# The decay multiply of the attention scores: one vector instruction of 1024 columns, or two of 512

## The chip, the cores and the metric

The kernel runs on all 8 cores of one Trainium2 chip, one copy of the same program per core, each on its own half of one sequence. The metric is the device time of the slowest core in microseconds (us). Work is done by TensorE (PE in the profile, its weight loads PEld), VectorE (DVE), ScalarE (ACT), and by DMA queues that GpSimd (POOL) and SyncE (SP) start.

## The reference, cut to what matters

One layer: layer norm, a linear attention with decay, a residual, layer norm, a mixture of seven routed experts and a shared one, a residual. The change is in the attention, per head and per block of 256 tokens:

```python
q, k, v = split(silu(hidden @ qkv_w.T))              # 32 heads of 64
def step(state, blk):                                # 8 blocks of 256 tokens
    qi, ki, vi = blk
    aw = einsum('bhid,bhjd->bhij', qi, ki) * dd      # scores times decay, 256 x 256 per head
    intra = einsum('bhij,bhjd->bhid', aw, vi)
    inter = einsum('bhid,bhde->bhie', qi * qd_, state)
    new_state = state * bd_ + einsum('bhsd,bhse->bhde', ki * kd_, vi)
    return (new_state, intra + inter)
```

## The kernel before

Each core computes 1024 tokens of output, which are four blocks of 256. The second core of a pair also computes keys and values of the 1024 tokens before its own, for the state that these leave behind; the first runs the same program on zeros.

The program is written out in order, per engine. `Prog.add` appends an instruction to its engine's list with the instructions that it depends on, and `finalize` turns these into semaphore waits ahead of it (`wait_ge`) and an increment on every instruction that another engine, or a later DVE or ACT instruction, depends on. A wait is left out where the engine has already waited for as high a count of the same semaphore. No engine's order is ever changed by a scheduler: what is listed first is issued first.

Layer norm and transposes come first (`stage_A`). Then a loop over four groups `g` of eight heads: key and value projections (`project`, matmuls at L368), transposes (L383), the state from the earlier tokens (L526 to L557), more transposes, and the query projections. After these comes the inner stage that the change touches: for each of four head pairs `c` and four blocks `blk`, which makes 64 blocks in all,

- `emit_aw` (L586): four score matmuls at L595 into PSUM, two per head (`hs` is the head of the pair, `cj` the half of the keys). Head 0 writes columns 0 to 511, head 1 columns 512 to 1023, of `PA` or `PD` in turn. It is called for block 0 ahead of the loop, and for `blk + 1` inside it, before the matmuls of `blk`.
- `ev` (L639): DVE multiplies the 1024 columns with the decay table `ddT` and writes them as bf16 to `awT`, which has two halves used in turn.
- On TensorE, for head 0 and then for head 1: two matmuls at L653 that read that head's 512 columns of `awT`, and one at L664 that adds the state's part. All six depend on `ev` or come behind it in TensorE's order; the output goes to `PC` or `PE` in turn.
- ACT copies the result out (L673). Two matmuls at L679 and L685 into the same PSUM tensor wait for that copy; they make the block's contribution to the state.
- DVE scales the state (L693, which waits for nothing late) and adds the contribution (L697, which waits for L685). ACT casts the state to bf16 (L702), which the L664 of the next block reads. In the last block of a head pair there is only a one-column copy (L708).
- At the start of each head pair ACT makes `ddT` (L612, L616), and DVE makes `qqd` in four instructions (L622) ahead of the first `ev`.

DVE's order is then L693, L697, the next block's L639, and so on: the next multiply stands behind L697, which waits for TensorE. After the last block TensorE goes on with the next group's projections, and after the fourth group with the residual, the gate, the output projection, the second layer norm, the router and the eight experts.

Of the kernel before, what the change touches and what calls it, by code (L numbers as in the profile page):

```python
# [8 lines left out]
ALU = mybir.AluOpType  # L9
# [184 lines left out]
def build_nc():  # L194
# [48 lines left out]
    p = Prog()  # L243
# [63 lines left out]
    ddT = sb_b("ddT", [128, 2048], BF16)  # L307
    awT = sb_b("awT", [128, 2048], BF16)
# [6 lines left out]
    for dst, src, key in [(ident_f, ident_f_h, "identf"), (ident_b, ident_b_h, "identb"),  # L315
# [15 lines left out]
              deps=p.rdep("onesrf", "gbS") + p.wdep("PC"))  # L331
    p.note_w(i, "PC")
    i2 = p.add("vector", lambda v: v.tensor_copy(gb_bc[:, :], PC[:, 0:7]),
               deps=p.rdep("PC") + p.wdep("gb_bc"))
# [138 lines left out]
    for g in range(4):  # L473
        i = p.add("sync", lambda s, g=g: s.dma_start(
            out=qdFg[:, :], in_=qdF_hh[:, g * 1024:(g + 1) * 1024]),
            deps=p.wdep("qdFg"))
# [4 lines left out]
            deps=p.wdep("kdTg"))  # L481
# [33 lines left out]
        for tc in range(8):  # L515
# [3 lines left out]
                deps=p.rdep("ktm", "kdTg") + p.wdep(("kkd", tc)))  # L519
# [4 lines left out]
                  deps=p.wdep("S", ("Sc", 0), ("Sc", 1), ("Sc", 2), ("Sc", 3)))  # L524
        p.note_w(i, "S", ("Sc", 0), ("Sc", 1), ("Sc", 2), ("Sc", 3))
        for c in range(4):  # L526
            ghp = g * 4 + c
            for pb in range(4):
# [5 lines left out]
                    deps=p.rdep("ktm", "vtm") + p.wdep("PC"))  # L534
# [10 lines left out]
                    deps=p.rdep("bdv") + p.wdep(("Sc", c)))  # L545
# [4 lines left out]
                    deps=(mm2,) + p.wdep(("Sc", c)))  # L550
# [4 lines left out]
                deps=p.rdep(("Sc", c)) + p.wdep(("Sbf", c)))  # L555
# [18 lines left out]
        for tc in range(8):  # L574
# [3 lines left out]
                deps=p.rdep("ktm", "kdTg") + p.wdep(("kkd", tc)))  # L578
# [7 lines left out]
        def emit_aw(c, blk):  # L586
            par = (c * 4 + blk) % 2
            AWP, awk = (PA, "PA") if par == 0 else (PD, "PD")
            awm = []
            for hs in range(2):  # L590
                for cj in range(2):
                    b0 = hs * 64
                    tp = (64, 0) if hs == 1 else None
                    i = p.add("tensor", lambda t, c=c, blk=blk, hs=hs, cj=cj, b0=b0,
                              tp=tp, AWP=AWP: t.matmul(  # L595
                        AWP[:, hs * 512 + cj * 256:hs * 512 + (cj + 1) * 256],
                        k_fm[b0:b0 + 64, c * 1024 + blk * 256 + cj * 128:
                             c * 1024 + blk * 256 + (cj + 1) * 128],
                        q_fm[b0:b0 + 64, c * 1024 + blk * 256:c * 1024 + (blk + 1) * 256],
                        start=True, stop=True, tile_position=tp),  # L600
                        deps=(p.rdep(("kf", g, c), ("vmain", g, c)) + p.wdep(awk))
                             if (hs == 0 and cj == 0) else ())
                    awm.append(i)
            p.note_r(awm[-1], ("kf", g, c), ("vmain", g, c))
            p.note_w(awm[-1], awk)
            return awm[-1]

        for c in range(4):
            ghp = g * 4 + c
            hA, hB = 2 * ghp, 2 * ghp + 1  # L610
            do = (c % 2) * 1024
            dA = p.add("scalar", lambda s, sl=neg_slope[hA], do=do: s.activation(  # L612
                ddT[:, do:do + 512], Darg[:, :], AF.Exp, scale=sl),
                deps=p.rdep("Darg") + p.wdep(("ddT", c % 2)))
            p.note_w(dA, ("ddT", c % 2))
            dB = p.add("scalar", lambda s, sl=neg_slope[hB], do=do: s.activation(  # L616
                ddT[:, do + 512:do + 1024], Darg[:, :], AF.Exp, scale=sl),
                deps=p.wdep(("ddT", c % 2)))
            p.note_w(dB, ("ddT", c % 2))
            qq = []  # L620
            for i4 in range(4):
# [4 lines left out]
                    deps=p.rdep(("vmain", g, c), "qdFg") +  # L626
# [5 lines left out]
            aw_last = emit_aw(c, 0)  # L632
            for blk in range(4):
                par = (c * 4 + blk) % 2
                AWP, awk = (PA, "PA") if par == 0 else (PD, "PD")
                IOP, iok = (PC, "PC") if par == 0 else (PE_, "PE")
                sbase = 256 if par == 0 else 512
                ao = par * 1024
                ev = p.add("vector", lambda v, AWP=AWP, ao=ao, do=do: v.tensor_tensor(  # L639
                    awT[:, ao:ao + 1024], AWP[:, :], ddT[:, do:do + 1024], ALU.mult),  # L640
                    deps=(aw_last, dA, dB) + p.wdep(("awT", par)))
                p.note_r(ev, awk)
                p.note_r(ev, ("ddT", c % 2))
                p.note_w(ev, ("awT", par))
                if blk < 3:
                    aw_last = emit_aw(c, blk + 1)
                last_io = None
                for hs in range(2):
                    b0 = hs * 64
                    tpc = (0, 64) if hs == 1 else None  # L650
                    for cj in range(2):
                        i = p.add("tensor", lambda t, c=c, blk=blk, hs=hs, cj=cj, b0=b0,
                                  tpc=tpc, IOP=IOP, ao=ao: t.matmul(  # L653
                            IOP[b0:b0 + 64, 0:256],
                            v_tm[:, (2 * blk + cj) * 512 + c * 128 + b0:
                                 (2 * blk + cj) * 512 + c * 128 + b0 + 64],
                            awT[:, ao + hs * 512 + cj * 256:ao + hs * 512 + (cj + 1) * 256],
                            start=(cj == 0), stop=False, tile_position=tpc),
                            deps=(ev,) + ((p.rdep("vtm") + p.wdep(iok))
                                          if (hs == 0 and cj == 0) else ()))  # L660
                        last_io = i
                    tpi = (64, 64) if hs == 1 else None
                    i = p.add("tensor", lambda t, c=c, blk=blk, hs=hs, b0=b0, tpi=tpi,
                              IOP=IOP, do=do: t.matmul(  # L664
                        IOP[b0:b0 + 64, 0:256],
                        S_bf[b0:b0 + 64, c * 128 + b0:c * 128 + b0 + 64],
                        qqd[b0:b0 + 64, do + blk * 256:do + (blk + 1) * 256],
                        start=False, stop=True, tile_position=tpi),
                        deps=p.rdep(("Sbf", c), ("qqd", c % 2)))
                    last_io = i  # L670
# [5 lines left out]
                    deps=(last_io,) + p.wdep("R3a"))  # L676
# [7 lines left out]
                    deps=p.rdep("ktm", "vtm") + p.wdep(iok))  # L684
# [48 lines left out]
    for tc in range(8):  # L733
# [3 lines left out]
            deps=p.wdep(("xs", k)))  # L737
        p.note_w(ld, ("xs", k))
        for q4 in range(4):
            tids = []  # L740
            for j in range(4):
# [4 lines left out]
                    deps=((ld,) + p.rdep("identf") + p.wdep("PC")) if j == 0 else ())  # L746
# [7 lines left out]
                deps=(tids[-1],) + p.wdep(*[("acc", q4 * 4 + j) for j in range(4)]))  # L754
# [5 lines left out]
    for mc in range(16):  # L760
        sq = p.add("scalar", lambda s, mc=mc: s.activation(
            tmpxb[:, :], R3[:, mc * 1024:(mc + 1) * 1024], AF.Square),
            deps=p.rdep("R3a") + p.wdep("tmpxb"))
# [3 lines left out]
        for hh in range(2):  # L767
# [4 lines left out]
                deps=(sq,) + ((p.rdep("onesb") + p.wdep("PA")) if mc == 0 and hh == 0 else ()))  # L772
# [4 lines left out]
              deps=p.rdep("PA", "epsc") + p.wdep("row1"))  # L777
# [3 lines left out]
              deps=p.rdep("row1") + p.wdep("row0"))  # L781
    p.note_w(i, "row0")
    for hh in range(2):
# [3 lines left out]
            deps=p.rdep("row0", "onesrf") + (p.wdep("PA") if hh == 0 else ()))  # L787
    p.note_w(i, "PA")
    i2 = p.add("vector", lambda v: v.tensor_copy(bc1[:, :], PA[:, :]),
               deps=(i,) + p.wdep("bc1"))  # L790
# [3 lines left out]
    for mc in range(16):  # L794
# [4 lines left out]
                   deps=p.rdep(pkey) + p.wdep("bcB"))  # L799
# [5 lines left out]
            deps=(sg,) + p.rdep(("sqd", mc)) + p.wdep("R3a") + p.rdep("R3a"))  # L805
# [5 lines left out]
            deps=(v3,) + p.rdep("nwP"))  # L811
# [6 lines left out]
    for mc in range(16):  # L818
# [3 lines left out]
        ev = p.add("vector", lambda v, P=P_t, mc=mc: v.tensor_tensor(  # L822
            acc[:, mc * 1024:(mc + 1) * 1024], acc[:, mc * 1024:(mc + 1) * 1024],
            P[:, :], ALU.add),
            deps=p.rdep(pkey, ("acc", mc)) + p.wdep(("acc", mc)))
# [5 lines left out]
    for pass_i, (func, dst_row) in enumerate([(AF.Square, 2), (AF.Identity, 1)]):  # L831
        for mc in range(16):
# [3 lines left out]
                deps=acc_all + p.wdep(sqk) + p.rdep(("acc", mc)))  # L836
            p.note_r(cv, ("acc", mc))
            p.note_w(cv, sqk)
            for hh in range(2):
# [4 lines left out]
                    deps=(cv,) + (p.wdep("PA") if mc == 0 and hh == 0 else ()))  # L844
# [5 lines left out]
            deps=p.rdep("PA") + p.wdep(f"rowL{dst_row}"))  # L850
# [4 lines left out]
              deps=p.rdep("rowL1") + p.wdep("rowL3"))  # L855
# [3 lines left out]
              deps=p.rdep("rowL2", "rowL3") + p.wdep("rowL4"))  # L859
# [3 lines left out]
              deps=p.rdep("rowL4", "epsc") + p.wdep("rowL3s"))  # L863
    p.note_w(i, "rowL3s")
    i = p.add("vector", lambda v: v.reciprocal(rowb[0:1, 0:1024], rowb[32:33, 1024:2048]),
              deps=p.rdep("rowL3s") + p.wdep("rowL0"))
# [4 lines left out]
        deps=p.rdep("rowL0", "rowL1") + p.wdep("rowL32"))  # L871
    p.note_w(i, "rowL32")
    for src_row, dst, dkey in [(0, bc1, "bc1"), (32, bcB, "bcB")]:
        for hh in range(2):
# [3 lines left out]
                deps=p.rdep(f"rowL{src_row}", "onesrf") + (p.wdep("PA") if hh == 0 else ()))  # L878
# [3 lines left out]
                   deps=(i,) + p.wdep(dkey))  # L882
        p.note_r(i2, "PA")
        p.note_w(i2, dkey)
    for mc in range(16):
# [3 lines left out]
            deps=p.rdep(("acc", mc), "bc1") + p.wdep("R1"))  # L889
# [5 lines left out]
            deps=(m1,) + p.rdep("bcB"))  # L895
# [5 lines left out]
    for kc in range(16):  # L901
        for hh in range(2):
# [4 lines left out]
                deps=(p.rdep(("ln2", kc)) + ((p.rdep("wrS") + p.wdep("PD"))  # L907
                      if kc == 0 and hh == 0 else ())) if hh == 0 else ())
# [4 lines left out]
              deps=p.rdep("PD", "brS") + p.wdep("rowG", "rowL0", "rowL1", "rowL2",  # L913
                                               "rowL3", "rowL3s", "rowL4", "row0", "row1",
                                               "rowL32"))
    p.note_r(i, "PD")
    p.note_w(i, "rowG")
    for tc in range(8):
        tg = p.add("tensor", lambda t, tc=tc: t.transpose(
            PC[:, 0:7], rowb[0:7, tc * 128:(tc + 1) * 128], ident_f[0:7, 0:7]),  # L920
            deps=p.rdep("rowG", "identf") + p.wdep("PC"))
        p.note_w(tg, "PC")
        ge = p.add("vector", lambda v: v.tensor_copy(routb[:, 0:7], PC[:, 0:7]),
                   deps=(tg,) + p.wdep("rt"))
# [4 lines left out]
                   deps=(ge,) + p.rdep("gb_bc"))  # L929
# [7 lines left out]
            deps=(e1,))  # L937
# [27 lines left out]
            deps=(pr2,) + p.wdep("PC"))  # L965
# [3 lines left out]
            deps=(tp_,) + p.wdep("probsTb"))  # L969
# [215 lines left out]
```

How the kernel before makes its waits and increments, by code:

```python
        def emit(eng_obj, e):  # L122
# [21 lines left out]
                    if rank >= 1:  # L144
                        key = (e, sub)
                        v = 16 * rank
                        if v > need.get(key, -1):
                            need[key] = v
                    dma_k += 1
                for (de, sub), v in sorted(need.items(), key=lambda x: (str(x[0][0]), -1 if x[0][1] is None else x[0][1], x[1])):
                    sh = sems[de][sub] if sub is not None else sems[de]
                    kk = (de, sub)
                    if v > last_wait.get(kk, 0):
                        eng_obj.wait_ge(sh, v)
                        last_wait[kk] = v
                inst = self.ops[i][1](eng_obj)
                if e in self.DMA_ENG:
                    sub, v = inc_info[i]
                    inst.then_inc(sems[e][sub], 16)
                elif marked[i]:
                    inst.then_inc(sems[e], 1)
            if e == "sync":
                for sub in range(NSUB):
                    tot = 0
                    k = 0
                    for i in eng_ops[e]:
                        if k % NSUB == sub:
                            tot = inc_info[i][1]
                        k += 1
                    if tot:
                        eng_obj.wait_ge(sems[e][sub], tot)
```

## Time and profile before

| what | us |
|---|---|
| median of the runs shown (2 runs: 4584.68 and 4809.08) | 4696.88 |
| the profiled execution | 4587.46 |
| span of its slowest core, core 0 | 4585.9 |
| spans of the other cores | 4573.8 to 4585.2 |
| TensorE busy, share of the span | 85% |
| DVE busy | 18% |
| ACT busy | 13% |

[...] The profile's page gives the busy time of each engine, the span in 40 slices, and the chain of work that ended last, followed back from the last instruction. An engine's idle time counts only where that chain runs through it.

### The profile page before, as it was taken

The page shows a single profiled execution, that of the slowest core. Times are in us where ns is not written, and L with a number is a line of the kernel's source. Part 1 is how long each engine was busy: PE and PEld are TensorE (multiplying, and loading weights), DVE is VectorE, ACT ScalarE, POOL GpSimd, SP SyncE. Part 2 cuts the span into 40 slices and gives each one's busy share as a digit, 9 for nine tenths or more (in the row PEclk, how much of TensorE's full clock was granted, in tenths as well). Part 3 has the DMA queues.
Part 4 walks back from the last instruction along what each step waited for, and adds up shares of the span by engine and source line. Part 5 has one row for each costly group of instructions (what it writes and reads, how often), then busy time and mean ns, then how long its engine had stood idle before and what let it go on. Part 6 is the DMA issues. An engine that isn't in the chain of part 4 may idle for free.

```text
span 4585.9 us, 43423 instructions; the slowest of 8 cores (4573.8 to 4585.9 us)
## 1 busy us (share of the span) xinstructions
PE 3903.7 (85%) x17686; PEld 1757.7 (38%) x18010; DVE 812.3 (18%) x1277; ACT 594.7 (13%) x691; POOL 249.9 (5%) x477
## 2 busy tenths in 40 slices
PE   1476967768658965999999999999999999999996
PEld 1232423324223412444444444444444444444443
DVE  3213031221322132011010010010110110110012
ACT  3311111011111031100100100100100100100100
POOL 0000000000000000000000000000000000000000
PEclk9986967769658967999999999999999999999997
DMA  3211111111113402444444444444444444444443
GB/s 106 74 28 28 31 25 28 24 46 33 19 55 56 74 9 42 74 74 75 77 72 76 74 74 74 74 74 74 77 71 74 77 72 77 74 74 78 74 69 96
DMA packets 75329, 284.47 MB, mean 62 GB/s; under 512 B 9814, under 2 KB 9975, under 8 KB 71038
## 3 DMA queue, kind: packets, MB, share of 16 engines
q0 software_dynamic: 67216, 243.39, 31.6%
q1 hardware_dynamic: 7918, 38.29, 2.4%
q8 instruction: 146, 2.39, 0.2%
q14 instruction: 49, 0.40, 0.0%
HBM read 516.55 MB, written 8.39 MB: 114 GB/s over the span
## 4 chain that ended last, share of the span: by engine, by line
PE 83%; DVE 8%; issue 4%; ACT 3%; DMA 1%; DVEq 0%; ACTq 0%; SPq 0%; POOLq 0%
PE PD L368 28%; PE PE L368 27%; PE PD L1040 10%; PE PE L1040 9%; PE PT L383 2%; DVE awT L639 2%; PE PE L653 1%; PE PC L653 1%; PE PC L743 1%; DVE statc L405 1%; PE PC L1076 1%; ACT R L447 1%; ACT R L673 1%; PE PE L664 0%; PE PC L664 0%
## 5 line engine op out<-in xcount | busy, mean ns | idle before, releaser
L368 PE MATMUL PD<-R,ring 128*128 128x512 bf16 x5772 | 1311.7, 383 | 26.3 <-ACT R L997 10.8
L368 PE MATMUL PE<-R,ring 128*128 128x512 bf16 x5762 | 1296.4, 380 | 9.6 <-ACT R L997 1.3
L368 PEld LDWEIGHTS PD<-R,ring 128*128 128x128 bf16 x5888 | 579.8, 99 | 736.0 <-issue 61.2
L368 PEld LDWEIGHTS PE<-R,ring 128*128 128x128 bf16 x5888 | 577.1, 98 | 700.4 <-issue 10.6
L1040 PE MATMUL PD<-R,ring 128*128 128x512 bf16 x2008 | 461.9, 386 | 30.0 <-DVE R L1024 21.0
L1040 PE MATMUL PE<-R,ring 128*128 128x512 bf16 x2006 | 449.5, 379 | 2.5 <-issue 0.5
L1017 DVE TENSOR_TENSOR R<-R 128x1024 bf16<-128x1024 bf16 x128 | 88.6, 692 | 1621.5 <-ACT R L1010 1621.5
L1040 PEld LDWEIGHTS PD<-R,ring 128*128 128x128 bf16 x2048 | 201.7, 99 | 283.0 <-issue 54.2
L1040 PEld LDWEIGHTS PE<-R,ring 128*128 128x128 bf16 x2048 | 199.5, 98 | 243.7 <-issue 5.5
L997 ACT ACTIVATE R<-PD,bupP 128x1024 bf16<-128x1024 f32 x56 | 62.3, 1113 | 1048.7 <-PE PD L368 925.4
L383 PE MATMUL PT<-ident_b,R 128*128 128x128 bf16 x256 | 32.4, 307 | 139.4 <-ACT R L447 124.3
L1054 DVE TENSOR_TENSOR acc<-acc,PD 128x1024 f32<-128x1024 f32 x56 | 68.4, 1221 | 347.9 <-PE PD L1040 335.6
L1054 DVE TENSOR_TENSOR acc<-acc,PE 128x1024 f32<-128x1024 f32 x56 | 68.4, 1221 | 318.0 <-PE PE L1040 318.0
L1010 ACT ACTIVATE R<-PD,bgtP 128x1024 bf16<-128x1024 f32 x56 | 62.4, 1113 | 327.8 <-PE PD L368 327.8
L997 ACT ACTIVATE R<-PE,bupP 128x1024 bf16<-128x1024 f32 x56 | 62.3, 1113 | 325.3 <-PE PE L368 325.3
L1010 ACT ACTIVATE R<-PE,bgtP 128x1024 bf16<-128x1024 f32 x56 | 62.4, 1113 | 323.5 <-PE PE L368 317.4
L344 POOL DMA_DIRECT2D ring<-i_wdn x112 | 59.1, 528 | 751.2 <-PE PE L1040 346.0
L344 POOL DMA_DIRECT2D ring<-i_wup x112 | 59.3, 529 | 723.7 <-PE PD L368 320.7
L344 POOL DMA_DIRECT2D ring<-i_wgt x112 | 59.1, 528 | 725.1 <-PE PE L368 412.5
L653 PE MATMUL PC<-awT,v_tm 128*64 128x256 bf16 x128 | 39.5, 412 | 61.3 <-DVE awT L639 61.3
L383 PEld LDWEIGHTS PT<-ident_b,R 128*128 128x128 bf16 x256 | 24.8, 138 | 146.8 <-issue 146.8
L653 PE MATMUL PE<-awT,v_tm 128*64 128x256 bf16 x128 | 39.7, 414 | 47.2 <-DVE awT L639 47.2
(168 smaller groups left out, 1601.7 us busy)
## 6 DMA issues: line engine op xcount, KB each, us to landing
ring<-i_wup POOLq DMA_DIRECT2D x112, 512.0 KB, 5.0
ring<-i_wgt POOLq DMA_DIRECT2D x112, 512.0 KB, 5.0
ring<-i_wdn POOLq DMA_DIRECT2D x112, 512.0 KB, 5.0
xstage<-i_xm SPq DMA_DIRECT2D x16, 1024.0 KB, 4.7
ring<-i_wk POOLq DMA_DIRECT2D x16, 512.0 KB, 5.0
xstage<-i_xp SPq DMA_DIRECT2D x8, 1024.0 KB, 5.1
ring<-i_wv POOLq DMA_DIRECT2D x16, 512.0 KB, 5.0
ring<-i_wq POOLq DMA_DIRECT2D x16, 512.0 KB, 5.0
```

Source lines behind the costliest of these rows:

```text
L344: i = p.add("gpsimd", lambda g, d=ring[s], so=src_ap: g.dma_start(out=d[:, :], in_=so), deps=p.wdep(key))
L368: t.matmul(P[:, hh * 512:(hh + 1) * 512], sl[:, kc * 128:(kc + 1) * 128], rb[:, kc * 1024 + hh * 512:kc * 1024 + (hh + 1) * 512], start=st ...
L383: ti = p.add("tensor", lambda t, j=j, c0=c0: t.transpose(PT[:, j * 128:(j + 1) * 128], src[:, c0:c0 + 128], ident[:, :]), deps=(p.wdep("PT ...
L405: i = p.add("vector", lambda v, k=k, so=so: v.reduce_sum(statc[:, so:so + 1], xstage[k][:, :], axis=mybir.AxisListType.X), deps=p.rdep(("x ...
L447: i = p.add("scalar", lambda s, k=k, so=so, lo=lo: s.activation(R3[:, lo:lo + 2048], xstage[k][:, :], AF.Identity, bias=statc[:, so + 8:so ...
L639: ev = p.add("vector", lambda v, AWP=AWP, ao=ao, do=do: v.tensor_tensor(awT[:, ao:ao + 1024], AWP[:, :], ddT[:, do:do + 1024], ALU.mult), ...
L653: tpc=tpc, IOP=IOP, ao=ao: t.matmul(IOP[b0:b0 + 64, 0:256], v_tm[:, (2 * blk + cj) * 512 + c * 128 + b0: (2 * blk + cj) * 512 + c * 128 + ...
L997: ev = p.add("scalar", lambda s, P=P_t, mc=mc, bup_col=bup_col: s.activation(R2[:, mc * 1024:(mc + 1) * 1024], P[:, :], AF.Identity, bias= ...
L1010: sv = p.add("scalar", lambda s, P=P_t, mc=mc, bgt_col=bgt_col: s.activation(R3[:, mc * 1024:(mc + 1) * 1024], P[:, :], AF.Silu, bias=bgtP ...
L1017: gv = p.add("vector", lambda v, mc=mc: v.tensor_tensor(R3[:, mc * 1024:(mc + 1) * 1024], R3[:, mc * 1024:(mc + 1) * 1024], R2[:, mc * 102 ...
L1040: t.matmul(P[:, hh * 512:(hh + 1) * 512], sl[:, kc * 128:(kc + 1) * 128], R3[:, kc * 1024 + hh * 512:kc * 1024 + (hh + 1) * 512], start=(k ...
L1054: av = p.add("vector", lambda v, P=P_t, mc=mc: v.tensor_tensor(acc[:, mc * 1024:(mc + 1) * 1024], acc[:, mc * 1024:(mc + 1) * 1024], P[:, ...
```

## The change

`emit_aw` returns two instructions in place of one: the second score matmul of head 0 and the second of head 1. The multiply becomes two DVE instructions of 512 columns, one per head. The first depends on head 0's score matmuls, the second on head 1's; both depend on the decay table as before, and the first alone carries the waits for `awT` to be free. The L653 matmuls of head `hs` depend on half `hs`. Nothing else is moved; the same columns are multiplied and the same matmuls follow in the same order.

```diff
-            return awm[-1]
+            return (awm[1], awm[3])
...
-                ev = p.add("vector", lambda v, AWP=AWP, ao=ao, do=do: v.tensor_tensor(
-                    awT[:, ao:ao + 1024], AWP[:, :], ddT[:, do:do + 1024], ALU.mult),
-                    deps=(aw_last, dA, dB) + p.wdep(("awT", par)))
-                p.note_r(ev, awk)
-                p.note_r(ev, ("ddT", c % 2))
-                p.note_w(ev, ("awT", par))
+                evh = []
+                for hs in range(2):
+                    e_ = p.add("vector", lambda v, AWP=AWP, ao=ao, do=do, hs=hs: v.tensor_tensor(
+                        awT[:, ao + hs * 512:ao + (hs + 1) * 512],
+                        AWP[:, hs * 512:(hs + 1) * 512],
+                        ddT[:, do + hs * 512:do + (hs + 1) * 512], ALU.mult),
+                        deps=(aw_last[hs], dA, dB) + (p.wdep(("awT", par)) if hs == 0 else ()))
+                    p.note_r(e_, awk)
+                    p.note_r(e_, ("ddT", c % 2))
+                    evh.append(e_)
+                p.note_w(evh[-1], ("awT", par))
...
-                            deps=(ev,) + ((p.rdep("vtm") + p.wdep(iok))
+                            deps=(evh[hs],) + ((p.rdep("vtm") + p.wdep(iok))
                                           if (hs == 0 and cj == 0) else ()))
```

## Rows read from the trace of the kernel before

**Rows 1.** The page: busy us of the engines; clock granted in 40 slices

```profile
PE 3903.7 (85%) x17686; PEld 1757.7 (38%) x18010; DVE 812.3 (18%) x1277; ACT 594.7 (13%) x691; POOL 249.9 (5%) x477
...
PEclk9986967769658967999999999999999999999997
```

**Rows 2.** The page: the chain that ended last, shares of the span

```profile
PE 83%; DVE 8%; issue 4%; ACT 3%; DMA 1%; DVEq 0%; ACTq 0%; SPq 0%; POOLq 0%
PE PD L368 28%; PE PE L368 27%; PE PD L1040 10%; PE PE L1040 9%; PE PT L383 2%; DVE awT L639 2%; PE PE L653 1%; PE PC L653 1%; PE PC L743 1%; DVE statc L405 1%; PE PC L1076 1%; ACT R L447 1%; ACT R L673 1%; PE PE L664 0%; PE PC L664 0%
```

**Rows 3.** Line L639: durations (min/median/max); who waited for it (us, times)

```profile
L639 DVE TENSOR_TENSOR awT<-PA,ddT x32: 1217/1218/1225, 387.3 to 1274.8; 128x1024 bf16<-128x1024 f32 x32
L639 DVE TENSOR_TENSOR awT<-PD,ddT x32: 1217/1218/1218, 391.8 to 1279.4; 128x1024 bf16<-128x1024 f32 x32
...
  PE PC L653: 61.3, 32
  PE PE L653: 47.2, 32
```

**Rows 4.** Timeline of one block, start and length in us

```profile
391.75 1.22 DVE L639 TENSOR_TENSOR awT<-PD,ddT 128x1024 bf16<-128x1024 f32 x1
391.93 0.31 ACT L702 ACTIVATE S_bf<-S_sb 128x128 bf16<-128x128 f32 x1 [1.07 <-DVE S_sb L697]
392.88 0.28 DVE L693 TENSOR_SCALAR S_sb<-S_sb,bdv 128x128 f32<-128x128 f32 x1
...
393.11 0.61 PE L653 MATMUL PE<-awT,v_tm 128*64 128x256 bf16 x2 [1.20 <-DVE awT L639]
...
393.65 0.42 PE L664 MATMUL PE<-qqd,S_bf 64*64 64x256 bf16 x1
...
394.00 0.63 PE L653 MATMUL PE<-awT,v_tm 128*64 128x256 bf16 x2
...
394.56 0.42 PE L664 MATMUL PE<-qqd,S_bf 64*64 64x256 bf16 x1
395.07 0.38 ACT L673 ACTIVATE R<-PE 128x256 bf16<-128x256 f32 x1 [2.84 <-PE PE L664]
...
395.60 0.27 PE L679 MATMUL PE<-v_tm,k_tm 128*128 128x128 bf16 x1 [0.62 <-ACT R L673]
...
396.15 0.29 DVE L697 TENSOR_TENSOR S_sb<-S_sb,PE 128x128 f32<-128x128 f32 x1 [2.99 <-PE PE L685]
396.36 1.22 DVE L639 TENSOR_TENSOR awT<-PA,ddT 128x1024 bf16<-128x1024 f32 x1
```

**Rows 5.** Groups of instructions, shapes apart: busy us, mean ns; idle before

```profile
L750 DVE COPY acc<-PC 128x512 f32<-128x512 f32 x32 | 22.1, 691 | 44.2 <-PE PC L743 44.2
L575 DVE TENSOR_TENSOR k_tm<-k_tm,kdTg 128x512 bf16<-128x512 bf16 x32 | 22.1, 691 | 3.3 <-DVE k_tm L575 0.5
```

**Rows 6.** Timeline where one head pair follows another

```profile
405.29 0.63 ACT L616 ACTIVATE ddT<-Darg 128x512 bf16<-128x512 f32 x1
...
405.38 1.42 DVE L622 TENSOR_TENSOR qqd<-q_fm,qdFg 128x256 bf16<-128x256 bf16 x4
405.53 0.64 PE L595 MATMUL PD<-q_fm,k_fm 64*128 64x256 bf16 x4
406.71 1.22 DVE L639 TENSOR_TENSOR awT<-PA,ddT 128x1024 bf16<-128x1024 f32 x1
```

**Rows 7.** Chain of waits at the end of the first group's stage

```profile
464.21 0.22 issue
464.43 5.71 PE PD L368 x19
```

**Rows 8.** Stretches: length, busy us of each engine, PEclk, DMA share, GB/s

```profile
405.00:420.00 15.00, 8.80 (x42) 2.95 (x40) 6.06 (x13) 2.60 (x7) 0.00 (x0) 0.50 0.00 0
465.00:480.00 15.00, 14.95 (x65) 6.53 (x65) 0.00 (x0) 2.56 (x3) 0.00 (x0) 0.92 0.00 1
```

**Rows 9.** Timeline: the first block of the first group

```profile
388.67 0.45 PE L653 MATMUL PC<-awT,v_tm 128*64 128x256 bf16 x2 [4.78 <-DVE awT L639]
```

## Prediction

> **What bounds the kernel now.** I read the page's busy times first: TensorE has something in flight for 85% of the span, DVE for 18%, ACT for 13% [rows 1]. The chain that ended last says the same with weights: 83% of the span lies on TensorE, and most of that is dense matmuls at L368 and L1040, which the change does not touch. But 8% lies on DVE, and the multiply at L639 has 2% of the span to itself [rows 2]. So there is a stretch in which DVE, with little to do overall, is what TensorE stands still for. The group of L639 shows how much: 64 instructions of 1.218 us, and TensorE waited for them 64 times, 61.3 + 47.2 = 108.5 us, 1.70 us a block in the mean [rows 3]. That 108.5 us (2.4% of the span) is the most that any edit of this wait alone could give.
>
> The timeline of one block shows the loop, with no slack in it [rows 4]. The multiply runs from 391.75 to 392.97; the first L653 starts at 393.11, 0.14 us after its end. TensorE needs 0.89 us for head 0 (393.11 to 394.00, where head 1's L653 starts), and with head 1 it is done shortly before ACT starts the copy at 395.07. The copy releases L679 at 395.60, this releases DVE's L697 at 396.15, and behind it in DVE's order stands the next multiply, at 396.36. One turn is 396.36 - 391.75 = 4.61 us. Each part waits for the part before it, so what is cut from the wait shortens the turn, as long as no other wait ends later.
>
> Over one stretch of this stage TensorE is busy 8.80 of 15 us at a granted clock of 0.50, which is the 1.2 GHz level; in the dense projections after it the clock is back up, 0.92 in the mean of the first 15 us [rows 8].
>
> **The change, part by part.**
>
> *The first half releases head 0 earlier.* Head 0's L653 reads 512 of the 1024 columns, and now waits for a multiply of 512. No row shows this very instruction with 512 columns. Two DVE rows have 512 columns and a similar form, a copy from PSUM and a bf16 product in SBUF: both 691 ns [rows 5]. The bounds: below, half of the whole, 609 ns, as if an instruction had no fixed part; above, the whole 1218 ns, as if it were all fixed. Far apart, but the two rows of the right width agree to the nanosecond, so I take 691. Head 0 starts 1.218 - 0.691 = 0.527 us earlier: with the same 0.14 us to the release, at 391.75 + 0.69 + 0.14 = 392.58 in place of 393.11.
>
> *The second half ends later than the whole did, and is covered.* L693 starts at 392.88, 0.09 us before the multiply ahead of it ends [rows 4], so neighbours on DVE overlap a little. The second half then starts 0.60 us after the first and ends at 1.29 us, 0.07 later than the whole did before; with no overlap it would end at 1.38. Head 1's L653 can start at 391.75 + 1.29 + 0.14 = 393.18 (393.27 without overlap). TensorE comes to it after head 0's work, at 392.58 + 0.89 = 393.47. The cover is head 0's three matmuls, with 0.29 us to spare (0.20 without overlap). If that cover were gone, the change would lose: head 1 would start 0.07 to 0.16 us later than the data came before. As it is, the second half costs nothing. L693 starts 0.07 us later, and nothing wants it before L697 at 396.15.
>
> *One more wait on TensorE per block,* ahead of head 1's L653. Queued behind it are head 1's matmuls, and ACT's copy waits for these. It is satisfied by the time it is reached. What a satisfied wait costs can be bounded: head 0's L664 has one ahead of it (for the new cast of the state), head 1's has none, and they start 0.54 us (393.65 - 393.11) and 0.56 us (394.56 - 394.00) after their pairs of L653 [rows 4]. So I take zero; the upper bound is a full release of 0.14 us, 64 x 0.14 = 9.0 us in all.
>
> *One more increment, on the second score matmul, and new waits on DVE.* Score matmuls of a block are issued during the block before and are long done, so their increment is hidden behind that block. In blocks 1 to 3 DVE has waited for L685, which is later in TensorE's order than the scores, so no wait is added. In block 0 of a head pair the scores end at 405.53 + 0.64 = 406.17 and the decay table at 405.92, while DVE is busy with L622 until the multiply at 406.71 [rows 6]; both halves find their data there.
>
> *What is late next.* The earlier L664 needs the state's bf16 cast: L702 ends at 391.93 + 0.31 = 392.24, and L664 moves from 393.65 to 393.12 [rows 4]. The spare is 0.74 us after a release of 0.14. TensorE itself waits 1.20 us in this block, the shortest kind; 0.67 of it stays. So in none of the 64 blocks does the wait vanish before the whole 0.527 us is taken. After the stage the next group's matmuls start 0.22 us behind L685 with no transfer to wait for [rows 7], and TensorE carries the gain on to the end.
>
> The sum: 64 x (1.218 - 0.691) = 33.7 us. Against the profiled execution's own time, 4587.46 us (span 4585.9 and 1.6 around it), that is 4553.8; from 4587.46 - 39.0 = 4548.5 (a half of 609 ns) to 4587.46 - 33.7 + 9.0 = 4562.8 (the new wait at its full price). The shown median of 4696.88 is the middle of one run that agrees with the profiled one (4584.68) and a disturbed one (4809.08); my number is for undisturbed runs and is 0.7% under 4584.68.
>
> **The rivals.**
>
> *A: half an instruction costs more than 691 ns,* or a small new wait eats part. For it: no row has a product of PSUM and SBUF at 512 columns. Against: the two rows of 691. Midway to the upper bound, (0.691 + 1.218) / 2 = 0.95 us, the gain is 0.27 x 64 = 17 us: 4570. At the bound there is no gain: 4587.
>
> *B: slower, because head 0 is in effect released by the second half.* Place: TensorE's wait ahead of head 0. Price: two instructions of 691 end to end are 1.382, 0.164 more than one of 1.218, so 64 x 0.164 = 10.5 us: 4598 (with the overlap 0.07 x 64 = 4.5: 4592). It decides from the point where head 0's release comes more than 1.218 us after the first half's start. Against it: L653 starts at 393.11 while L693, issued behind the multiply, still runs until 393.16 [rows 4], so a release does not wait for the following DVE instruction. The Trainium skill, "VectorE: DVE Perf Modes", section "The DRAIN you can't avoid", says that a DVE operation's successor starts only once the pipeline is empty, and the same page's errata section that many small tiles pay a fixed cost each; both speak against splitting. The trace agrees on the fixed cost (twice 691 is more than 1218), and not on the strict order (0.09 us of overlap).
>
> *C: TensorE's clock goes up in the stage.* The same work in a turn of 4.08 us in place of 4.61 makes it 59% x 4.61 / 4.08 = 66% busy. At the higher level a pair of L653 takes 0.45 us [rows 9] against 0.61 [rows 4], 0.16 less; two such pairs, two L664 at half that, and L679 with L685 at half a pair's columns give 0.32 + 0.16 + 0.08 = 0.56 us a block, 36 us more: 4518. If every matmul on the turn (0.89 + 0.91 for the heads, some 0.4 for L679 and L685) took half, it would be 1.1 x 64 = 70 more: 4483. Against it: the clock stays at 0.50 with 59% busy, and the rise comes in a stretch with 14.95 of 15 us busy [rows 8]. The Trainium skill, "TensorE: Matmul & The Clock Gate", section "What's actually happening", says that the engine is throttled by default and that activity releases it; by that rule a denser stage could cross over. No row shows this stage at 66%.
>
> **How the numbers follow.** The forecast, its own range 4548 to 4563: 0.72. A: 0.12. B: 0.09. C: 0.07. Two undisturbed times of the same kernel here differ by 3 us, and the cores of one execution by 12 (4584.68 beside 4587.46, and the spans), so I add some 10 us at each side and reach into A: 4538 to 4577 leaves out C, B and the dearer part of A. About 2% (92 us) is what a measurement of this kernel can tell from no change. The forecast, A and B are within it; only C at its upper bound (70 + 34 = 104 us) is past it, 0.03. Slower by 92 us would take 1.43 us a block, longer than the whole multiply; nothing here has that price: 0.02. The rest, 0.95, is within 2%.
>
> **What would show it.** Right: two L639 rows of about 0.69 us, the second starting 0.60 after the first; the first L653 0.14 us behind the first half; head 1's L653 still 0.89 us behind head 0's; a turn of 4.08 us; TensorE's wait for L639 down from 108.5 to about 75 us; clock 0.50. Wrong: halves clearly over 0.7 us (A); head 0 starting behind the second half (B); a granted clock above 0.50 in the stage (C); or head 1's L653 named as waiting for the second half, which would mean that the cover is too short.

## The result, and the profile after

The changed kernel is faster by 0.7%: the ratio of its time to that of the kernel before, on the same chips, is 0.993 with a 95% interval of 0.991 to 0.995. The profiled execution took 4553.64 us (span 4552.1) against 4587.46 (span 4585.9), 33.8 us less. The median of the 11 runs is 4560.93, of 10 runs of before 4808.37; some executions of either kernel are disturbed (up to 5086 and 5208 us; in the former the cores of one die had a granted clock of 0.81, those of the other 0.91), and the ratio is taken over the others.

The multiply's line, now L641, with 128 instructions: name, then durations in ns (min/median/max), first and last start; below, who waited for it (us in total, times). The kernel after:

```profile
L641 DVE TENSOR_TENSOR awT<-PA,ddT x64: 678/681/693, 385.2 to 1243.0; 128x512 bf16<-128x512 f32 x64
L641 DVE TENSOR_TENSOR awT<-PD,ddT x64: 678/682/684, 388.9 to 1247.1; 128x512 bf16<-128x512 f32 x64
...
  PE PC L658: 44.4, 32
  PE PE L658: 30.1, 32
```

Against [rows 3]: a half takes 0.682 us where the whole took 1.218, and TensorE's 64 waits fell from 108.5 to 74.5 us. That is 34.0 us, and the span fell by 33.8. The whole gain of this pair of executions is in these rows.

One block of the kernel after, in order of time (start, length; L658, L669, L678, L698 and L702 are the former L653, L664, L673, L693 and L697):

```profile
406.58 1.28 DVE L641 TENSOR_TENSOR awT<-PD,ddT 128x512 bf16<-128x512 f32 x2
...
407.41 0.60 PE L658 MATMUL PE<-awT,v_tm 128*64 128x256 bf16 x2 [0.67 <-DVE awT L641]
407.78 0.27 DVE L698 TENSOR_SCALAR S_sb<-S_sb,bdv 128x128 f32<-128x128 f32 x1
...
407.94 0.42 PE L669 MATMUL PE<-qqd,S_bf 64*64 64x256 bf16 x1
...
408.29 0.63 PE L658 MATMUL PE<-awT,v_tm 128*64 128x256 bf16 x2
...
408.85 0.42 PE L669 MATMUL PE<-qqd,S_bf 64*64 64x256 bf16 x1
409.37 0.38 ACT L678 ACTIVATE R<-PE 128x256 bf16<-128x256 f32 x1 [2.31 <-PE PE L669]
...
410.45 0.29 DVE L702 TENSOR_TENSOR S_sb<-S_sb,PE 128x128 f32<-128x128 f32 x1 [2.40 <-PE PE L690]
...
410.65 1.28 DVE L641 TENSOR_TENSOR awT<-PA,ddT 128x512 bf16<-128x512 f32 x2
```

Set beside [rows 4]: the two halves together take 1.28 us, 0.06 longer than the whole. Head 0's first matmul starts 407.41 - 406.58 = 0.83 us after the first half's start, where it was 393.11 - 391.75 = 1.36. Its wait is 0.67 us, and was 1.20. Head 1's matmuls stand 0.88 us behind head 0's, as before, with no wait put down to the second half. The turn is 410.65 - 406.58 = 4.07 us, and was 4.61.

One stretch of the stage (length, busy us of PE, PEld, DVE, ACT, POOL, granted clock, DMA share, GB/s):

```profile
405.00:420.00 15.00, 9.34 (x43) 3.09 (x42) 6.32 (x17) 3.61 (x9) 0.00 (x0) 0.50 0.00 0
```

TensorE is busy 62% of this stretch, after 59% [rows 8], and the clock is 0.50 as before. The stretch reaches into the next head pair, whose first products (L622) start at 418.60. Over the one turn shown above TensorE is busy 2.78 of 4.07 us, 68%; over the turn of [rows 4] it was 2.78 of 4.61, 60%.

### The profile page after: what moved, and what is told of

Same layout as the page of the kernel before. It is cut to its first block, busy times and chain, and to the rows that moved or that the text cites. A ratio compares the mean times of both kernels' runs of the same rounds, so it can differ in the third digit from the quotient of the medians.

```text
span 4552.1 us, 43567 instructions; the slowest of 8 cores (4543.9 to 4552.1 us)
## 1 busy us (share of the span) xinstructions
PE 3906.3 (86%) x17686; PEld 1758.2 (39%) x18010; DVE 816.1 (18%) x1341; ACT 594.7 (13%) x691; POOL 250.0 (5%) x477
## 4 chain that ended last, share of the span: by engine, by line
PE 84%; DVE 7%; issue 4%; ACT 3%; DMA 1%; DVEq 0%; ACTq 0%; SPq 0%; POOL 0%; POOLq 0%
PE PD L368 28%; PE PE L368 27%; PE PD L1045 10%; PE PE L1045 10%; PE PT L383 2%; DVE awT L641 1%; PE PE L658 1%; PE PC L658 1%; PE PC L748 1%; DVE statc L405 1%; PE PC L1081 1%; ACT R L447 1%; ACT R L678 1%; PE PE L669 0%; DVE xstage L1091 0%
## 5 line engine op out<-in xcount | busy, mean ns | idle before, releaser
L1029 DVE TENSOR_TENSOR R<-R,bc 128x1024 bf16<-128x1024 bf16 x112 | 77.5, 692 | 12.0 <-DVE R L1022 0.5
L658 PE MATMUL PC<-awT,v_tm 128*64 128x256 bf16 x128 | 38.7, 404 | 44.4 <-DVE awT L641 44.4
```

The lines of the kernel that those rows point to most:

```text
L658: tpc=tpc, IOP=IOP, ao=ao: t.matmul(IOP[b0:b0 + 64, 0:256], v_tm[:, (2 * blk + cj) * 512 + c * 128 + b0: (2 * blk + cj) * 512 + c * 128 + ...
L1029: last = p.add("vector", lambda v, mc=mc: v.tensor_tensor(R3[:, mc * 1024:(mc + 1) * 1024], R3[:, mc * 1024:(mc + 1) * 1024], bc1[:, :], A ...
```

## The experiments

All are compared with the kernel before on the same chip. The theory, T: head 0 is released 0.53 us earlier in each of 64 blocks, on a loop of waits without slack. Rivals: the gain comes from the split as such; it is too small to be told from none; the loop has other limits.

**The changed kernel again.** No edit.

> The changed kernel itself, once more, beside the kernel before on the same chip. Theory T (the gain is the earlier release of head 0, 64 blocks of 0.53 us): 34 us less than before, ratio 0.9926, and the interval lies wholly below 1, because undisturbed times of one kernel scatter by a few us and not by 2%. Rival N (33 us is within what a measurement cannot tell from no change): an interval that holds 1.

Ratio 0.9932 (0.9912 to 0.9951). The interval lies below 1. Rival N falls.

**Both heads wait for the second half.**

```diff
-                            deps=(evh[hs],) + ((p.rdep("vtm") + p.wdep(iok))
+                            deps=(evh[1],) + ((p.rdep("vtm") + p.wdep(iok))
```

> The multiply is split in two as in the changed kernel, but both heads' matmuls wait for the second half. T: nothing is released earlier and the second half ends 0.06 to 0.07 us later than the whole did, so the turn is 4.67 us and the kernel is 4 us slower than before (about 4592 beside 4587.5, ratio 1.001), 38 us slower than the changed one. Rival S (the split itself gives the gain, for example because two short instructions run faster or free the scores' tensor sooner): about 4554, as the changed kernel.

Ratio 1.0023 (1.0009 to 1.0037): slower than before by 4 to 17 us, and slower than the changed kernel. Rival S falls: the two short instructions gain nothing, they cost a little. Who waited for the multiply, and one turn, on core 0 (span 4588.2 us; the slowest core had 4610.7, with the same waits, 63.5 and 49.2):

```profile
  PE PC L658: 63.5, 32
  PE PE L658: 49.2, 32
```

```profile
394.69 1.29 DVE L641 TENSOR_TENSOR awT<-PA,ddT 128x512 bf16<-128x512 f32 x2
...
396.13 0.61 PE L658 MATMUL PC<-awT,v_tm 128*64 128x256 bf16 x2 [1.46 <-DVE awT L641]
...
399.38 1.28 DVE L641 TENSOR_TENSOR awT<-PD,ddT 128x512 bf16<-128x512 f32 x2
```

TensorE waits 112.7 us, 4.2 more than before, and the turn is 399.38 - 394.69 = 4.69 us where 4.67 was expected. The trace gives 4 us; the ratio's middle gives 10, and its interval reaches down to 4. Where the other 6 would come from, if they are real, was not looked for.

**Four quarters.** Each L653 matmul waits for its own 256 columns.

```diff
-            return (awm[1], awm[3])
+            return (awm[1], awm[1], awm[3], awm[3])
...
-                for hs in range(2):
+                for hs in range(4):
...
-                        awT[:, ao + hs * 512:ao + (hs + 1) * 512],
+                        awT[:, ao + hs * 256:ao + (hs + 1) * 256],
...
-                            deps=(evh[hs],) + ((p.rdep("vtm") + p.wdep(iok))
+                            deps=(evh[2 * hs + cj],) + ((p.rdep("vtm") + p.wdep(iok))
```

> The multiply in four instructions of 256 columns, each L653 matmul waiting for its own quarter. By the rows of 256 columns (L622: 0.42 us each, one every 0.33 us) the first matmul starts 0.56 us after the first quarter's start in place of 0.82, the second waits for the second quarter until 0.89, the state's matmul starts at 1.23, head 1's first at 1.58 in place of 1.71, and head 1's second finds its quarter at 1.55. Theory Q1 (a satisfied wait costs nothing, and the weight load of a matmul behind a wait is still done ahead): 0.13 us a block, 8 us less than the changed kernel, about 4545. Theory Q2 (a wait keeps the next weight load from being done ahead, so the second matmul of a head starts 0.34 us behind the first in place of 0.20): head 1's second matmul starts at 1.92 as before, no gain, about 4554. Rival Q3 (four instructions make DVE the bound): slower than the changed kernel.

Ratio 0.9917 (0.9900 to 0.9935); the profiled execution took 4548.09 us, 5.6 less than the changed kernel's. The intervals of the two overlap, so the ratio alone doesn't part Q1 from Q2. The timeline of one block on core 0 does; below it, who waited for the multiply:

```profile
393.44 1.41 DVE L641 TENSOR_TENSOR awT<-PD,ddT 128x256 bf16<-128x256 f32 x4
...
394.00 0.72 PE L658 MATMUL PE<-awT,v_tm 128*64 128x256 bf16 x2 [0.94 <-DVE awT L641]
...
394.66 0.42 PE L669 MATMUL PE<-qqd,S_bf 64*64 64x256 bf16 x1
...
395.01 0.64 PE L658 MATMUL PE<-awT,v_tm 128*64 128x256 bf16 x2
...
396.09 0.38 ACT L678 ACTIVATE R<-PE 128x256 bf16<-128x256 f32 x1 [2.16 <-PE PE L669]
```

```profile
  PE PC L658: 36.4, 32
  PE PE L658: 21.5, 32
```

Head 0 starts at 0.56 us, the state's matmul at 1.22, head 1 at 1.57, as expected (0.56, 1.23, 1.58). Head 1's pair takes 0.64 us as without a wait in it (0.63), so Q2 falls: no cost of a satisfied wait is seen here. From the first DVE start to ACT's copy it is 2.65 us, and 409.37 - 406.58 = 2.79 with halves. Q3 falls too. The waits listed fall from 74.5 to 57.9 us, 0.26 us a block: the first matmul now waits for 0.41 us of multiply in place of 0.68. Only 0.14 of that is gained, because the second matmul now waits for its own quarter. Most of what halves left of the wait stays.

**State matmuls first.** The two state matmuls and DVE's update move ahead of the block's L653 matmuls, into a PSUM bank of their own. The diff is shortened; `wio` and `wst` are the waits that the two outputs need.

```diff
+                wio = p.wdep(iok)
+                wst = p.wdep("ST") + st0
+                mm1 = ...  PE_[:, 512:640] ... deps=p.rdep("ktm", "vtm") + wst
+                mm2 = ...  PE_[:, 512:640]
+                dec, ad = ...                        # L693 and L697, or L708
                 last_io = None
                 for hs in range(2):
...
-                mm1, mm2, dec, ad                    # from behind ACT's copy
```

> The split kernel with the two state matmuls (L679, L685) and DVE's update of the state moved ahead of the block's L653 matmuls, into a PSUM bank of their own, so that neither the copy by ACT nor the next multiply stands in the loop any more. T: the loop of waits is broken, the multiply of the next block runs during the matmuls of this one, and the turn is what TensorE needs: 1.82 us for the heads, 0.39 for the state, 0.85 for the scores, 3.07 us in place of 4.07. That is 64 us less than the changed kernel, about 4490. If TensorE's clock rises in the stage because it is now busy all the time, half of that turn again is lost, down to some 2 us where DVE (1.28 + 0.48) is next: about 4430. Rival W (another wait takes the place, for example the cast of the state by ACT): 4554 or more.

The first set of runs gave a lowest time of 4474.2 us and no ratio, so the same kernel ran once more:

> The same kernel as state_first, for an undisturbed comparison; its first runs held one undisturbed time, 4474 us. T: about 4474, ratio 0.975, 80 us less than the changed kernel: the loop of waits is broken, and the head pair's boundary is the only place where TensorE still waits for the multiply. Rival W (another wait takes the place): 4554 or more.

Ratio 0.9745 (0.9718 to 0.9773), 4470.82 us in the profiled execution: 83 less than the changed kernel. Rival W falls. One turn with the start of the next, and the waits for the multiply (core 2, the slowest):

```profile
396.59 0.64 PE L687 MATMUL PE<-awT,v_tm 128*64 128x256 bf16 x2
...
397.24 1.28 DVE L641 TENSOR_TENSOR awT<-PA,ddT 128x512 bf16<-128x512 f32 x2
...
398.42 0.61 PE L595 MATMUL PD<-q_fm,k_fm 64*128 64x256 bf16 x4
...
398.96 0.29 PE L654 MATMUL PE<-v_tm,k_tm 128*128 128x128 bf16 x1
...
399.29 0.64 PE L687 MATMUL PC<-awT,v_tm 128*64 128x256 bf16 x2
...
399.93 1.28 DVE L641 TENSOR_TENSOR awT<-PD,ddT 128x512 bf16<-128x512 f32 x2
```

```profile
  PE PC L687: 29.7, 16
```

The multiply at 397.24 is done 0.77 us before its matmuls start at 399.29. The turn is 2.70 us, and TensorE has no wait in it; I had put it at 3.07, with 0.85 for the four scores, which take 0.54 (398.42 to 398.96). TensorE is busy 5.00 of the 5 us from 395 to 400 at a granted clock of 0.50, so the rise of the clock that the expectation allowed for did not come. Only the 16 first blocks of a head pair still wait for the multiply.

**State matmuls first, multiply whole.** The same move in the kernel before.

> State matmuls first, as in state_first, but with the multiply as one instruction of 1024 columns, as in the kernel before. T: inside a head pair the multiply runs during the matmuls of the block before, so it no longer matters when its first half is done; only the first block of each head pair, 16 of the 64, still waits for it, and there the whole multiply costs 0.53 us more: 16 x 0.53 = 8 us more than state_first, about 4482. Rival M (the split is worth as much here as in the changed kernel): 34 us more, about 4508.

Ratio 0.9756 (0.9727 to 0.9785), 4477.79 us in the profiled execution, 7 more than with halves. Rival M falls: 34 us more would be a ratio of 0.982, above the interval.

```profile
  PE PC L682: 38.3, 16
```

This is core 5, the slowest; core 2 has 38.3 too. TensorE's wait is 8.6 us longer (38.3 - 29.7) over the same 16 blocks, 0.54 each. That is the change's own worth per block, at the only blocks where a wait is left. The intervals of the two ratios overlap, so the 8 us stand on the trace's row.

**The next head pair prepared ahead.** State matmuls first, halves, and the decay table, the L622 products and the first scores of a head pair issued during the pair before. The diff is shortened: `emit_exp` makes the decay table and `emit_qq` the L622 products, and both are gone from their old place.

```diff
+            if mcl == 3:
+                nxt = emit_exp(0)
...
                 if blk < 3:
                     aw_last = emit_aw(c, blk + 1)
+                elif c < 3:
+                    emit_qq(c + 1)
+                    aw_last = emit_aw(c + 1, 0)
...
+                if blk == 2 and c < 3:
+                    nxt = emit_exp(c + 1)
```

> state_first, and the preparation of a head pair (the two Exp of the decay table, the four L622 products, the scores of its block 0) issued during the head pair before; for the first head pair of a group the two Exp stand ahead of the last query projection's Silu. In state_first TensorE waited 29.7 us for the multiply at these 16 places. T: these 29.7 us go, about 4445. Rival: the preparation delays ACT's cast of the state or DVE's next multiply by as much, or two table loads more per group on ACT end on the path: 4474 or more.

Ratio 0.9675 (0.9649 to 0.9700), 4441.11 us in the profiled execution: 113 less than the changed kernel, and the fastest version here. The rival, 4474 us or more, falls. In the list of waits of core 1, the slowest (who waited for whom: us in total, times, longest), the multiply has almost gone:

```profile
PE PC L702 <- DVE awT L653: 3.8, 5, 1.4
```

Stretches on core 0 of this kernel, columns as above:

```profile
385.00:390.00 5.00, 4.34 (x31) 1.69 (x31) 4.66 (x13) 2.90 (x6) 0.00 (x0) 1.00 0.00 2
390.00:395.00 5.00, 3.44 (x17) 1.28 (x17) 3.54 (x9) 1.65 (x5) 0.00 (x0) 0.71 0.00 0
395.00:420.00 25.00, 25.00 (x112) 8.14 (x111) 18.37 (x44) 7.13 (x20) 0.00 (x0) 0.50 0.14 43
...
665.00:690.00 25.00, 25.00 (x117) 11.35 (x116) 0.00 (x0) 5.38 (x5) 1.06 (x2) 1.00 0.16 24
```

From 395 to 420 us the records show TensorE busy without a gap. In this part of the stage no wait is left that shows, and the bound is TensorE itself at a granted clock of 0.50.

## Why the prediction was right or wrong

**The mechanism and its price: right, term by term.** The wait that shrank is the one named, and by the amount named: 34.0 us off TensorE's wait where the sum had 33.7, 4.07 us a turn where it had 4.08, a time of 4553.64 us where it had 4553.8. The forecast's own range, 4548 to 4563, holds it. That the time agrees within 0.2 us is luck: the times of the changed kernel that the ratio is taken over run from 4549.9 to 4568.3 us, and the ratio's interval leaves 23 to 41 us for the gain. The rows of the waits and of the turn carry the account, not the last digit of the time.

**The half at 691 ns: 9 too much.** It measured 682. The bounds from half (609) to whole (1218) were far apart; the rows of the right width were the right choice. 64 x (1.218 - 0.682) = 34.3.

**The second half covered: right.** It starts 0.60 us after the first (1.28 - 0.68), as expected, and head 1's matmuls stand 0.88 us behind head 0's. The late release shows the price without the cover: 4.2 us more waiting than before, where the prediction had 0.07 x 64 = 4.5.

**New waits at nothing: right.** The quarters put a wait ahead of each of the four L658 matmuls of a block; where it was satisfied, no cost is visible.

**What is late next: right.** The state's matmul at L669 came 0.53 us behind the pair before it (407.94 - 407.41), with no wait put down to the cast. No later wait took the gain; the loop had no slack.

**The step that failed is what a measurement can tell apart.** The prediction said that about 2%, 92 us, is what a measurement of this kernel can tell from no change, and so it put 0.95 on "within 2%", as if its own 33.7 us could not be seen. That term was some ten times too large. The interval of the ratio, 0.991 to 0.995, is 0.2% wide to either side, 9 us, and lies clear of 1; so does that of the second set, 0.9912 to 0.9951. The times of the kernel before that the ratios are taken over lie between 4581 and 4592 us, but for one of 4621. The 2% came from no row, and the rows for a better figure stood in the prediction: two times 3 us apart, from which it took 10 us at each side for its own range. The change did stay within 2%, as it had said; what does not follow is that it could not be told from none. The right reading was: faster by 0.7%, and told apart from no change.

**The rivals.** A (dearer halves) fell with the 682 ns. B (release by the second half) is what the late-release kernel does, whose matmuls of both heads wait for the second half. In the changed kernel head 0 starts 0.83 us after the first half's start, while the second half still runs, so B falls. Of the Trainium skill, "VectorE: DVE Perf Modes", section "The DRAIN you can't avoid", the prediction gave one half under B: the section goes on that a next operation which is not held starts earlier. So the 0.09 us of overlap, and the 0.60 us between two halves of 0.68, do not contradict it. For C (the clock) the prediction expected 66% busy; over a turn it was 68%, and the clock stayed at 0.50. The "ahead" kernel goes further: at 25.00 of 25 us busy it is still at 0.50. So C fell too. Its price was also read from the wrong row: the pair of 0.45 us [rows 9] ran while the clock fell (the mean from 388.6 to 389.2 us is 0.71). In the "ahead" kernel such pairs take 0.38 to 0.41 us where the clock is 1.00, 0.20 to 0.23 less than 0.61 and not 0.16.

**Why the gain is small beside the wait.** The multiply cost TensorE 108.5 us. The split cuts 0.53 us from each wait, because a part of the multiply still stands in the loop. The state-first kernels take the multiply out of the loop, with ACT's copy: 83 us less than the changed kernel. In them the split is worth only the 8.6 us at the boundaries. The prediction did not ask whether the next multiply has to stand behind an L697 that waits for ACT's copy. This order, not the multiply's length, was the larger cost: with the multiply left whole the move alone gives some 110 us (4587.46 - 4477.79).

## What to carry to other kernels

Where a matmul waits for an elementwise result, cut the producer at the column where the first consumer's part ends; the gain per turn is the difference of the two durations, as long as the first consumer's work covers the rest and no other wait in the loop ends later. Before cutting, look at what the producer itself waits for: here two matmuls that need none of its data stood behind its consumers and held up the next turn, and moving them gave more than the cut. And judge whether a gain can be seen by the scatter of repeated times and the interval of the ratio, not by a fixed share.

## What the runs showed of the hardware that was not expected

TensorE's granted clock stayed at 0.50, the 1.2 GHz level, through 25 us in which the records show it busy all the time ("ahead", core 0, 395 to 420 us). Later projections of the same kernel (665 to 690 us), with the same 25.00 of 25 us, have 1.00. In the first stage of "ahead" core 0 came in at 1.00 (385 to 390, 4.34 of 5 us busy). From 390 to 392 it was busy 0.44 of 2 us, still at 1.00; from 392 to 393 the mean was 0.56. Then it was 0.50 to the stage's end, and 0.94 from 426 to 428 us, in the next projections, which start at 422.49. Core 4 came in at 1.00 too (375 to 380 us) and was at 0.50 from 385. The stage's matmuls use 64 rows or 64 columns of the array, or 128 columns of data, and the projections use 128 x 128 with 512; what makes the difference was not tried. The ends of matmuls in the records are modelled, so two stretches that both show 25.00 of 25 us need not be equally full. The Trainium skill, "TensorE: Matmul & The Clock Gate", section "What's actually happening", says that the throttled state is the default and that activity releases it. The rows of the projections agree; the stage, as busy in the records, was not released.

Cutting this DVE instruction costs little: one of 1024 columns takes 1.218 us, two of 512 take 1.28 together and four of 256 take 1.41.
